# A decoder kernel: last readout over two PSUM banks, last chain earlier in issue order, attention's first fills spread

**Profiler page.** The page is one execution under the profiler, slowest core; times in us unless marked ns, Lnnn a source line. Parts: engine busy times, 40 slices in busy tenths (PEclk is TensorE's granted clock), DMA queues, the critical chain, the costliest instruction groups (busy, mean ns, idle before and its releaser), DMA issues. The chain is left out here.

```text
span 2962.7 us, 41501 instructions
## 1 busy us (share of the span) xinstructions
PE 2087.9 (70%) x11052; PEld 1171.3 (40%) x11052; DVE 2176.3 (73%) x10063; ACT 1751.9 (59%) x5698; POOL 654.3 (22%) x343
## 2 busy tenths in 40 slices
PE   6233655556455564655566899999999998888986
PEld 3122443344343443443344333333333333555553
DVE  5899999999999999999984455555555553276557
ACT  3678888888888888888841344444444443222231
POOL 0000000000000000000001366666666666000000
PEclk9555555565555655555555899999999998899898
DMA  5632223222223222222200000000000000210100
GB/s 124 140 94 61 55 48 66 53 52 67 48 52 67 51 53 66 53 49 65 53 4 4 4 13 17 16 7 16 16 11 12 16 11 20 73 37 14 43 8 8
DMA packets 86798, 123.55 MB, mean 42 GB/s; under 512 B 17444, under 2 KB 65224, under 8 KB 86600
## 3 DMA queue, kind: packets, MB, share of 16 engines
q1 hardware_dynamic: 86600, 121.37, 17.1%
HBM read 100.33 MB, written 21.00 MB: 41 GB/s over the span
## 5 line engine op out<-in xcount | busy, mean ns | idle before, releaser
L1505 ACT ACTIVATE mix_cand<-mix_pre,mixer_cbuf 128x32 f32<-128x32 f32 x2048 | 592.8, 289 | 167.8 <-DVE mix_pre L1435 83.6
L1502 ACT ACTIVATE mix_cand<-mix_state,mixer_cbuf 128x32 f32<-128x32 f32 x2048 | 652.7, 319 | 34.9 <-DVE mix_state L1427 4.7
L1936 DVE TENSOR_REDUCE self_tops<-self_rough 128x2 f32<-128x1024 f32 x256 | 311.7, 1217 | 411.6 <-PE self_rough L1708 411.6
L1422 DVE SCALAR_TENSOR_TENSOR mix_prod<-mixer_keys,mixer_cbuf,mix_cand 128x65 f32<-128x65 f32 x2048 | 582.1, 284 | 34.2 <-ACT mix_cand L1505 27.1
L1435 DVE SCALAR_TENSOR_TENSOR mix_pre<-mixer_keys,mix_gap,mix_state 128x32 f32<-128x32 f32 x2048 | 525.8, 257 | 27.8
L1427 DVE SCALAR_TENSOR_TENSOR mix_state<-mix_cand,mixer_cbuf 128x32 f32<-128x32 f32 x2048 | 506.9, 247 | 0.1
L1534 PE MATMUL mix_out<-all_ident,mix_state 128*128 128x128 f32 x512 | 162.0, 417 | 486.3 <-ACT mix_flat L1486 430.6
L1922 POOL TENSOR_TENSOR self_psum<-self_psum,self_prob 128x1024 f32<-128x1024 f32 x192 | 451.3, 2350 | 160.4 <-ACT self_prob L1849 151.1
L1849 ACT ACTIVATE self_prob<-self_sco 128x1024 f32<-128x1024 f32 x256 | 261.5, 1024 | 118.9 <-PE self_sco L1721 108.2
L886 POOL TENSOR_TENSOR mix_st_norm_rstd<-mix_st_norm_var,mix_half 128x2 f32<-128x2 f32 x24 | 16.7, 697 | 1318.1 <-DVE mix_st_norm_var L879 1318.1
L1534 PEld LDWEIGHTS mix_out<-all_ident,mix_state 128*128 128x128 f32 x512 | 82.6, 207 | 568.6 <-ACT mix_flat L1486 502.6
(11 more groups left out here) (386 smaller groups left out, 3257.7 us busy)
## 6 DMA issues: line engine op xcount, KB each, us to landing
mixer_keys<-k_rows SPq DMA_DIRECT2D x256, 260.0 KB, 4.9
aT_rows<-self_aT SPq DMA_DIRECT2D x32, 256.0 KB, 2.3
two_aT<-aT_rows SPq DMA_DIRECT2D x8, 1024.0 KB, 6.9
coef_rows<-mixer_coef SPq DMA_DIRECT2D x4, 1280.0 KB, 7.1
mixer_cbuf<-coef_rows SPq DMA_DIRECT2D x64, 80.0 KB, 5.4
k_rows<-mixer_krow SPq DMA_DIRECT2D x32, 65.0 KB, 4.6
proj_xin<-in_xT SPq DMA_DIRECT2D x8, 256.0 KB, 3.2
mix_st_xin<-in_x SPq DMA_DIRECT2D x8, 256.0 KB, 5.5
```

The costliest lines, as they stand in the source:

```text
L1422: dve.scalar_tensor_tensor(prod[:, b, :], keys[:, h, b, s_, :], coef(NIB, h, s_, b), cand[:, b, s % 2, :], ALU.mult, ALU.mult, accum_out=g ...
L1502: act.activation(cand[:, b, (s + 1) % 2, NS:2 * NS], state[:, hp, sp_, b, :], ACT.Copy, scale=cbuf[:, h, KEEP, b, s_:s_ + 1]).then_inc(kep ...
L1505: act.activation(cand[:, b, (s + 1) % 2, 0:NS], pre[b], ACT.Tanh, scale=cbuf[:, h, BETA, b, s_:s_ + 1]).then_inc(c_ready[b], 1)
L1936: dve.tensor_reduce(tops[:, kh, t, :], rough[:, :, :], AX.X, ALU.max).then_inc(rough_taken, 1)
```

**Timings so far.**

| what | us |
|---|---|
| median of three runs (lowest, highest) | 2963.14 (2959.21, 2965.66) |
| profiled execution, its own time | 2964.39 |
| its span in the trace | 2962.7 |
| last `renew` of the recurrence starts | 1509.77 |
| last copy into `keep_xT` (end of the mix stage) starts | 1618.89 |
| first matmul of self-attention starts | 1623.19 |
| first `self_prob` (exact scores' exponential) starts | 1655.96 |
| granted PE clock, 1620 to 1630 | 0.53 |
| granted PE clock, 1630 to 1640 | 0.98 |
| granted PE clock, 1640 to 1650 | 0.50 |
| x_rows stores (L1373 and loads L2277), issue to landing, lowest, median, highest | 2.1, 4.3, 10.0 |

**Reference program.**

```python
def step(S, inp):                       # recurrence over the sequence
    delta = v_t - einsum('bnij,bnj->bni', S, kn)
    S_upd = tanh(beta_t[..., None] * S + delta[..., :, None] * kn[..., None, :])
    S_new = (1.0 - w) * S + w * S_upd
    Sq = einsum('bnij,bj->bni', S_new, q_t)
    out_t = einsum('bn,bnd->bd', sm, Sq * (Sq * sigmoid(Sq)))
x = _layernorm(x + _L0_attn_ref(x, ...))             # the recurrence
x = _layernorm(x + _L0_xattn_ref(x, ctx_1024, ...))  # 16 heads, 77 keys
x = _layernorm(x + _L0_ffn_ref(x, ...))              # entmax gates, 1024 wide, gelu
x = _layernorm(x + _L1_attn_ref(x, ...))             # self-attention, 16 heads of 64
x = _layernorm(x + _L1_xattn_ref(x, ctx_1024, ...))
x = _layernorm(x + _L1_ffn_ref(x, ...))              # fp4 feed-forward
```

**Change tried.** In the mix stage the last chunk's states are turned through two banks, those of `pre`, which the recurrence no longer needs, and each part of them is read out as soon as ACT has copied it. The last round's chain is taken out of `Beside`'s queue and gets one of its own that starts at slot T - 18 on PE and DVE and T - 16 on ACT, so that its instructions stand among those of the round before; `GAPS` is laid out anew. In self-attention, K0, K1 and Q0 are filled first; Q1, V0 and V1 follow after rough scores 1, 3 and 5, and the eight rough scores of the first half alternate between two pairs of banks.

```diff
--- before.py
+++ after.py
@@ -1282,7 +1282,7 @@
 
 class Later:
 
-    GAPS = ((3, 7), (19.5, 2), (25.5, 2), (45, 7), (66, 10), (77, 14), (91.5, 4), (108.5, 4), (116.5, 2), (126.5, 6))
+    GAPS = ((0.5, 5), (3.5, 1), (6.5, 1), (8, 1), (27, 8), (48, 11), (59, 14), (73.5, 6), (90.5, 8), (98.5, 2), (108.5, 6))
 
     def __init__(self, room, ident, ones, blockmask, headmask):
         self.context = ContextWeights(room, "xa", True, ident, ones, blockmask, headmask)
@@ -1340,7 +1340,8 @@
         state = sb("state", [P, 2, CH, B, NS])
         flat = sb("flat", [P, FLIPS, P])
         half, root, wout = sb("half", [P, B]), sb("root", [P, B, E16]), sb("wout", [P, D])
-        pre = [room.ps(f"pre{b}", [P, 512])[:, 0:NS] for b in range(B)]
+        pre_banks = [room.ps(f"pre{b}", [P, 512]) for b in range(B)]
+        pre = [bank[:, 0:NS] for bank in pre_banks]
         out = room.ps("out", [P, 512])
         flip, acc = out[:, 0:2 * P], out[:, 2 * P:2 * P + ROUND * B]
         banks = [room.ps(f"bank{i}", [P, 512]) for i in range(5)]
@@ -1358,6 +1359,15 @@
         layer = StepLayer(room, banks, acc, context, experts, ident, half, root, wout, xT_all, read_summed, steps_in)
         ctx.callback(room.clear_sems)
         block = ctx.enter_context(nc.Block())
+
+
+        LEAD, ACT_LEAD = 18, 16
+
+        def ends(*parts):
+            for half_step in range(2 * ROUND + 60):
+                for part in parts:
+                    part.until(T + half_step / 2)
+
         PER_LOAD = steps_in.PER_LOAD
 
         @block.sync
@@ -1443,7 +1453,7 @@
             experts.setup_dve(dve)
             link = StepLinks(dve, layer.links)
             beside = Beside((0, set_up(link)),
-                            *(((i + 1) * ROUND, layer.dve(dve, i, link)) for i in range(NI)))
+                            *(((i + 1) * ROUND, layer.dve(dve, i, link)) for i in range(NI - 1)))
             for s in range(T):
                 h, s_ = divmod(s % RING, CH)
                 c = s // CH
@@ -1465,9 +1475,7 @@
                 dve.wait_ge(c_ready[b], T + 1)
                 renew(b, T, w_last[:, b:b + 1])
             rest = Beside((T, later.dve(dve, keys[:, :, :, :, :].rearrange("p h b s j -> p (h b s j)"))))
-            for half_step in range(2 * ROUND + 60):
-                rest.until(T + half_step / 2)
-                beside.until(T + half_step / 2)
+            ends(beside, rest, Beside((T - LEAD, layer.dve(dve, NI - 1, link))))
 
         @block.scalar
         def _(act):
@@ -1475,6 +1483,11 @@
 
                 act.wait_ge(in_loaded[c % 2], PER_LOAD * (c // 2 + 1))
                 act.activation(keys[:, c % 2, :, :, 2 * NS], cbuf[:, c % 2, VNEG, :, :], ACT.Copy).then_inc(keys_ready, 1)
+
+            def take_last(i):
+                if i % 2 == 0:
+                    act.wait_ge(flipped, FLIPS // 2 * (NCH - 1) + i // 2 + 1)
+                act.activation(flat[:, i, :], pre_banks[i // 2 % 2][:, (i % 2) * P:(i % 2 + 1) * P], ACT.Copy).then_inc(flat_ready, 1)
 
             def take_flip(c, i):
 
@@ -1492,7 +1505,7 @@
                 later.context.setup_act(act)
 
             lay_v(0)
-            beside = Beside((0, set_up()), *(((i + 1) * ROUND, layer.act(act, i)) for i in range(NI)))
+            beside = Beside((0, set_up()), *(((i + 1) * ROUND, layer.act(act, i)) for i in range(NI - 1)))
             for s in range(T):
                 h, s_ = divmod(s % RING, CH)
                 hp, sp_ = divmod((s - 1) % RING, CH)
@@ -1509,9 +1522,10 @@
                 if s_ == 12 and c + 1 < NCH:
                     lay_v(c + 1)
                 beside.until(s)
+            act.wait_ge(read_summed, NCH - 1)
             for i in range(FLIPS):
-                take_flip(NCH - 1, i)
-            beside.until(2 * T)
+                take_last(i)
+            ends(beside, Beside((T - ACT_LEAD, layer.act(act, NI - 1))))
 
         @block.gpsimd
         def _(pool):
@@ -1553,7 +1567,7 @@
                 pe.wait_ge(w_loaded, 16 * NB)
                 pe.wait_ge(experts.loaded, experts.LOADS)
 
-            beside = Beside((0, set_up()), *(((i + 1) * ROUND, layer.pe(pe, i)) for i in range(NI)))
+            beside = Beside((0, set_up()), *(((i + 1) * ROUND, layer.pe(pe, i)) for i in range(NI - 1)))
             for s in range(T):
                 c, s_ = divmod(s, CH)
                 if c > 0 and s_ in (3, 6, 9, 12):
@@ -1561,10 +1575,34 @@
                 if c > 0 and s_ == 15:
                     read_out(c - 1)
                 beside.until(s)
+            def turn_last(part):
+
+
+                if part >= 2:
+                    pe.wait_ge(flat_ready, (NCH - 1) * FLIPS + 2 * (part - 1))
+                for i in range(2):
+                    n = 4 * part + 2 * i
+                    mm = pe.transpose(pre_banks[part % 2][:, i * P:(i + 1) * P],
+                                      state[:, (NCH - 1) % 2, n:n + 2, :, :].rearrange("p s b j -> p (s b j)"), ident[:, :])
+                mm.then_inc(flipped, 1)
+
+            def read_last(part):
+                pe.wait_ge(flat_ready, (NCH - 1) * FLIPS + 2 * part + 2)
+                for i in (2 * part, 2 * part + 1):
+                    at = ((NCH - 1) * FLIPS + i) * 4
+                    mm = pe.matmul(acc[:, at % (ROUND * B):at % (ROUND * B) + 4], flat[:, i, :], qbd[:, at:at + 4], start=True, stop=True)
+                if part == 3:
+                    mm.then_inc(read_summed, 1)
+
+            for b in range(B):
+                pe.wait_ge(state_ready[b], T + 1)
+            turn_last(0)
+            turn_last(1)
             for part in range(4):
-                turn_states(NCH - 1, part)
-            read_out(NCH - 1)
-            beside.until(2 * T)
+                read_last(part)
+                if part < 2:
+                    turn_last(part + 2)
+            ends(beside, Beside((T - LEAD, layer.pe(pe, NI - 1))))
 
 
 def self_attention(nc, ident, ones, xT, w, w_qkv, aT_rows):
@@ -1589,7 +1627,8 @@
         att, den, rden, aT = sb("att", [P, 2, HALF]), sb("den", [P, HALF]), sb("rden", [P, HALF]), sb("aT", [P, 2, HALF])
         sco, rough = room.ps("sco", [P, 2, 2, 512]), room.ps("rough", [P, 2, 512])
         out, misc = room.ps("out", [P, 512]), room.ps("misc", [P, 512])
-        ahead_banks = [out[:, :]] + [sco[:, i, u, :] for i in range(2) for u in range(2)] + [misc[:, :]]
+        ahead_banks = [out[:, :], sco[:, 0, 0, :], sco[:, 0, 1, :], misc[:, :], out[:, :], sco[:, 0, 0, :]]
+        first_rough = (rough, sco[:, 1, :, :])
         qk_loaded, v_loaded, setup = sem("qk_loaded"), sem("v_loaded"), sem("setup")
         stored = [sem("stored0"), sem("stored1")]
         made, taken = sem("made"), sem("taken")
@@ -1699,13 +1738,13 @@
                 wait(pe, taken, fills.before(name))
                 pe.transpose(misc[:, 0:P], wide_top[:, :, :].rearrange("p u d -> p (u d)"), ident[:, :]).then_inc(made, 1)
 
-            def rough_scores(hp, b, hf, r):
+            def rough_scores(hp, b, hf, r, to=rough, behind=0):
                 t, kh = divmod(r, 2)
 
-                wait(pe, rough_taken, hp * NROUGH + r)
+                wait(pe, rough_taken, hp * NROUGH + r - behind)
                 for u in range(2):
                     rows = slice(u * AD, (u + 1) * AD)
-                    mm = pe.matmul(rough[:, u, :], qkb[rows, b, 0, hf * HALF + t * P:hf * HALF + (t + 1) * P],
+                    mm = pe.matmul(to[:, u, :], qkb[rows, b, 0, hf * HALF + t * P:hf * HALF + (t + 1) * P],
                                    qkb[rows, b, 1, kh * HALF:(kh + 1) * HALF], start=True, stop=True)
                 mm.then_inc(rough_ready, 1)
 
@@ -1734,9 +1773,12 @@
                 mm.then_inc(attended, 1)
 
             pe.wait_ge(setup, 5)
-            for name, bank in zip(AHEAD, ahead_banks):
+            ahead = Ahead()
+
+            def fill_first(name, bank):
                 if name[0] == "V":
                     quad = int(name[1])
+                    pe.wait_ge(taken, quad + 1)
                     for t in range(QT):
                         for f in range(KT):
                             mm = pe.matmul(bank[:, t * P:(t + 1) * P], xT[:, f, 0, (QT * quad + t) * P:(QT * quad + t + 1) * P],
@@ -1747,10 +1789,15 @@
                         mm = pe.matmul(bank, w[:, f, c * P:(c + 1) * P], xT[:, f, 0, half * HALF:(half + 1) * HALF],
                                        start=(f == 0), stop=(f == KT - 1))
                 mm.then_inc(made, 1)
-            ahead = Ahead()
+
+            fills_first = list(zip(AHEAD, ahead_banks))
+            for name, bank in fills_first[0:3]:
+                fill_first(name, bank)
             pe.wait_ge(taken, ahead.after("Q0"))
             for r in range(NROUGH):
-                rough_scores(0, 0, 0, r)
+                rough_scores(0, 0, 0, r, first_rough[r % 2], 1)
+                if r in (1, 3, 5):
+                    fill_first(*fills_first[3 + r // 2])
             turn_tops(ahead, "TOP0", 0)
 
```

(6 more changed lines are left out.)

**Outcome.** Run time went down by 0.68%.

The changed kernel takes 2941.11 us (median of four runs, 2940.77 to 2943.27) against 2961.18 us (2956.88 to 2965.66, four runs): 20 us less. The ratio is 0.9932 with a 95% interval of 0.9917 to 0.9948, that is 15 to 25 us. The forecast was 2948, with a range of 2941 to 2956.

The account below looks back on a forecast made before the run. The prediction took serial chains between short instructions to bound both changed stretches. Gains of 8.8 and 7.5 us, less 1.3 for store and clock, make 15 us, thus 2948 us; the range is 2941 to 2956.

Parts of the forecast that it names:

- two serial chains: End of the mix stage and beginning of attention: chains between short instructions; time removed comes off the end, 8.8 and 7.5 us.
- Two banks hide ACT's copies of the turned states, 2.2 us: After the last recurrence step: PE's waits for ACT's four copies, about 2.2 us, vanish; `acc` is whole near 1516.8.
- The mix (the gate ahead of norm 1) is made while PE does norm 3 of the round before: Last round: mix matmuls follow at about 1520.5, take 3.9 us; norm 1 starts near 1525, not 1533.77, 8.8 us earlier.
- The store of x may cost a microsecond: End of the mix stage: storing x may hold norm 1 up by a microsecond.
- Two pairs of banks and spread fills, 7.5 us: Attention, Q0's copy to joined tops: DVE's eight 1.23 us maxima nearly touch; 11.5 us instead of 19.2, gain 7.5 us.
- The high clock: Attention's beginning: if PE's clock falls to half, Q1, V0 and V1 take twice as long and 3 us are left.
- The clock and the store of x take 1.3 us off: In the sum for both changed stretches: 1.3 us subtracted from the gains for a lower PE clock and storing x.
- The portions of the later weights still fit into DVE's waits: End of the mix stage: the portions, laid out anew, still seem to fit DVE's waits, some by half a microsecond.
- The forecast's way to a slower kernel: Both stretches lose the high clock and DVE's fuller portions delay cross-attention: over 20 us, near 2970 us; slower 0.02.

**Why the forecast held its direction and range, and where its terms were off.**

The main cause: two serial chains lost waits, and what this took out came off the end. With the end of the mix stage changed alone the kernel took 2951.01 us and with attention's beginning alone 2952.26 us, against 2960.04; the whole change took 2941.11 against 2961.18. Comparing one trace of each kernel, 9.6 us were gained from the end of the recurrence to norm 1 of the last round and 8.8 us from attention's first matmul to the joined tops (the last of the eight maxima), 18.4 of 23.0 us; most of the rest, 4.7 us, is a higher PE clock behind each of the two.

- *Two banks hide ACT's copies of the turned states, 2.2 us.* Right in kind, 3.1 us in size: the readout ended 6.15 us behind the start of the last recurrence step instead of 9.21. With the two-bank turn alone norm 1 came 3.1 us sooner than in the profiled run before (2.2 us sooner than in another trace of the same old code), and the median gained 2.0 us (interval 1 to 8 us).
- *The mix (the gate ahead of norm 1) is made while PE does norm 3 of the round before, its matmuls take 3.9 us as before, and norm 1 starts 8.8 us earlier.* The overlap was right, and norm 1 came 9.6 us earlier; that the size fits so well is partly luck, as two misses cancel. The mix matmuls took 2.3 us instead of 3.8, at a higher clock, and then a portion of the later weights on DVE kept norm 1 from starting: PE was done at 1522.4, DVE began at 1525.0. The new order gives most of the gain: with two banks and the old order PE still waited 3.2 us for the mix and norm 1 stood 20.9 us behind the recurrence, with the new order and the new portions 14.4.
- *The store of x may cost a microsecond.* It cost nothing that shows: norm 1's output (ACT, 1527.30) followed DVE's last value of the norm, not the store.
- *Two pairs of banks and spread fills, 7.5 us.* Right in kind, 8.8 us up to the joined tops. From the copy of the third fill (Q0) to the joined tops the forecast had 11.5 us (against 19.2 before, which is 7.7 us less and not 7.5); it took 10.6. With the six fills put together again and the two pairs of banks kept, it was 5.9 us; the spreading gives the other 2.9. The high clock was a condition of the forecast, and it held through the spread fills. A part of the 8.8 us is clock too: before, six of the eight pairs of rough-score matmuls took 0.61 us and stood in the chain, where after all took 0.39 us.
- *The clock and the store of x take 1.3 us off.* This is the step that failed, in sign and size. The forecast had the clock as a risk alone; in the traces it was a gain, 3.4 us in the cross-attention and 1.3 us in attention's first scores. In the cross-attention PE did its 300 matmuls in 25.7 us instead of 34.4, at a granted clock of 0.74 instead of 0.54. The test: six useless 128x256 products laid into PE's waits of the kernel before, and nothing else changed, brought that stretch from 44.0 us (42.6 in another trace of the old code) to 36.1 us and the kernel from 2959.69 to 2955.03 us (ratio 0.9988, 0.9978 to 0.9997). So the clock follows from what PE did in the stretch and just before it. That fewer waits ahead of a stretch raise it is what the traces side by side show: 0.66 to 0.74 in the five kernels with the two-bank turn, 0.54 in the two kernels with the old end of the mix stage and no added work. This agrees with the Trainium skill, "TensorE: Matmul & The Clock Gate", the section "What's actually happening" in Part 1: the default state is the slow one, and recent activity of PE releases it.
- *The portions of the later weights still fit into DVE's waits.* They didn't in the trace. By the forecast's count, against the PE times of the old trace, some fit by half a microsecond; with PE at the high clock its sums for norm 2 were ready at 1561.1 and DVE came to them at 1565.6, and norm 1 was held up in the same way. With 13 portions moved behind norm 2 the stretch from norm 1 to norm 2 took 36.5 instead of 40.6 us, but the median of four runs, 2942.05 us, shows no gain over 2941.11; so the cost is seen in one trace and not in the time.

The 15 us forecast and the 23.0 us of the traces differ by the clock (4.7 instead of -1.3) more than by the two chains (18.4 instead of 16.3). The medians' 20 us is the better measure of the change, and with 2941.1 us it lies at the very edge of the forecast range of 2941 to 2956, so the range held narrowly; one execution before and one after differ from it by as much as two executions of the same code differ. The forecast's way to a slower kernel, both stretches losing the high clock, ran the other way round in both; only its fuller portions on DVE did hold up the chain, at norm 1 and norm 2.

**What to carry to other kernels.**

In a chain of short instructions over several engines, look at the program order of each engine for work that is ready but stands behind another chain's wait; interleaving the two chains, with the portions of other work laid out anew, gave more here (6.5 us) than hiding the copies behind a second bank (3.1 us). A producer that waits for its consumer's release needs a second buffer, and the independent work that stood ahead of the chain belongs between its steps: in attention 5.9 and 2.9 us. Where a stretch runs at half of PE's clock, taking waits out ahead of it can give more than the waits, and work on another engine that was laid out for the slow clock must then be counted anew.

**What the runs showed of the hardware.**

- Added useless PE work made a stretch of the kernel before shorter: six products of 128x256 in idle places, 44.03 to 36.10 us, granted clock 0.54 to 0.78.
- With attention's six fills put together and two pairs of banks, PE's clock fell while it had only rough scores to do, with idle times of 0.74 us between pairs of matmuls: a pair took 0.39 us up to the one that started at 1627.34, and 0.61 us from 1628.47.
- The same code differs from trace to trace: 44.03 and 42.57 us for the cross-attention of the kernel before, 28.74, 27.76, 28.64 and 28.60 us for attention's beginning, and the end of the recurrence lay between 1505.9 and 1510.6 us. Single traces can't settle a difference of 2 us, and four runs that lie up to 11 us apart, as with the 13 portions moved, can't settle one of 4.
